# Batched score groups, later weight loads, and a re-ordered end in an attention recommender on 8 cores

## The edit

- Score groups of two steps are issued one after the other (steps 1 and 2, 3 and 4, ...).
- The gathers of steps 5 to 15 and of group 0 are let go two units earlier, that of step 4 one unit.
- The four loads of dense-layer weights wait for unit 40 instead of the first score group; the sum of two blocks of `W_top1` comes last on GpSimd.
- In step 15 unit 1 and half of unit 3 are emptied by VectorE. There the sizes go into `diag`, so that these ReLUs need only a bias.
- The middle stage's exponents come one ReLU sooner; the last scores go ahead of the sums, and one pooled set goes to another PSUM bank.
- The spreads of step 15 contract over 32 partitions instead of 128, the four strips in an order by which neighbours use other partitions, with two dummy matmuls between rows. The last pooled set follows the spreads.

```diff
--- before.py
+++ after.py
@@ -40,7 +40,7 @@
 IDX_COLS = GROUP_COL + STEPS
 
 CHUNKS = ((1,), (2,), (3,), (4, 5), (6, 7), (8, 9), (10, 11), (12, 13), (14, 15))
-CHUNK_AT = {0: ((1, 0), (3, 1)), 1: ((2, 2),), 2: ((3, 3),), 4: ((1, 4),), 6: ((1, 5),), 8: ((1, 6),), 9: ((1, 7),), 10: ((2, 8),)}
+CHUNK_AT = {0: ((1, 0), (3, 1)), 1: ((2, 2),), 2: ((3, 3),), 4: ((1, 4),), 6: ((1, 5),), 8: ((1, 6),), 9: ((1, 7),), 10: ((1, 8),)}
 
 
 
@@ -49,18 +49,21 @@
 EARLY, MIDDLE, LATE, LAST = range(len(STAGES))
 SUMMED = ((EARLY, EARLY), (MIDDLE, LATE), (LAST, LAST))
 GPB = 3
-SPACED_FROM, GATE_UNITS, GATE_STEP = 3, 1, 3
-LINES_CLEARED_AFTER, BAND_CLEARED_AFTER, PICK_MADE_AFTER, W1_ADDED_AFTER = 7, 9, 11, 13
+GATES = {3: 1, 4: 3}
+GATES.update({g: 3 * g - 10 for g in range(5, STEPS + 1)})
+LOADS_FROM_UNIT = 40
+LINES_CLEARED_AFTER, BAND_CLEARED_AFTER, PICK_MADE_AFTER = 8, 10, 12
 POOLED = STAGES[LATE][1]
 SETS = tuple((g, min(GPB, m1 - g)) for m0, m1 in (STAGES[EARLY], (STAGES[EARLY][1], POOLED)) for g in range(m0, m1, GPB))
 EARLY_SETS = sum(1 for of in SETS if of[0] < STAGES[EARLY][1])
-EARLY_SET_AT = {(13, 3): 0, (14, 2): 1, (15, 1): 2}
-SCORES_AT = {(14, 0): 12, (14, 1): 13, (15, 0): 14}
-SCORES_AT.update({(n, 1): n - 2 for n in range(2, 14)})
+SET_AHEAD_OF_SCORES, SET_BEHIND_SCORES = {(14, 0): 0, (15, 0): 2}, {(14, 1): 1}
+SCORES_AT = {(2, 3): (0,), (4, 1): (1, 2), (6, 1): (3, 4), (8, 1): (5, 6), (10, 1): (7, 8), (12, 1): (9, 10),
+             (13, 1): (11,), (14, 0): (12, 13), (15, 0): (14,)}
 FULL = (15,)
 EARLY_MAX_AT, EARLY_FOLD_AT = 12, 13
-EXP_AT = {(11, 0): EARLY, (14, 2): MIDDLE, (15, 0): LATE}
+EXP_AT = {(11, 0): EARLY, (14, 1): MIDDLE, (15, 0): LATE}
 WARM_UPS = (10, 2, 0)
+BY_VECTOR = ((15, 1),)
 
 H1, H2 = 512, 256
 K1, C1 = 3, H1 // P
@@ -169,6 +172,7 @@
         inner_ready = sem("inner_ready")
         x_ready = sem("x_ready")
         rel_ready = sem("rel_ready")
+        rel_by_vector = sem("rel_by_vector")
         fm_ready = sem("fm_ready")
         scores_done = sem("scores_done")
         own_max_ready = sem("own_max_ready")
@@ -213,10 +217,6 @@
         def chunk_of(step):
             return next(c for c, groups in enumerate(CHUNKS) if step in groups)
 
-        def gather_gate(g):
-
-            return max(1, GATE_UNITS + GATE_STEP * (g - SPACED_FROM))
-
         def halved_through(n):
             return sum(1 for k in range(n + 1) if k not in FULL)
 
@@ -224,19 +224,21 @@
 
             return DUOS * SIDES * min(n + 1, 2) + SIDES * max(n - 1, 0)
 
-        def strip(ps, c):
-            return ps[STRIP * c:STRIP * c + STRIP, :]
+        def strip(tile, c):
+            return tile[STRIP * c:STRIP * c + STRIP]
 
         def scores_ps(stage):
             return (s_ps, m_ps, m_ps, s_ps)[stage]
 
         def pool_ps(k):
-            return s_ps if k < EARLY_SETS else m_ps
+            return s_ps if k < EARLY_SETS else x_ps[:, L1_GROUP, 0, :] if k == EARLY_SETS else m_ps
 
         def steps_summed(g):
             first, last = SUMMED[g]
             return STAGES[first][0], STAGES[last][1]
 
+
+        RELS_BY_SCALAR = UNITS * STEPS - 1
 
         L1_GROUP, SPREAD_GROUPS = (UNITS * STEPS - 3) % X_GROUPS, ((UNITS * STEPS - 1) % X_GROUPS, (UNITS * STEPS - 2) % X_GROUPS)
 
@@ -262,7 +264,7 @@
             sp.dma_start(idx_in[:, :, :], ids).then_inc(ids_loaded, 16)
             sp.dma_start(params[:, :], attn_params).then_inc(params_loaded, 16)
 
-            sp.wait_ge(scores_done, 1)
+            sp.wait_ge(rel_ready, LOADS_FROM_UNIT)
             sp.dma_start(w1[:, :, :], w_top1.rearrange("(k p) n -> p k n", p=P)).then_inc(mlp_loaded, 16)
             sp.dma_start(w2[:, :, :], w_top2.rearrange("(k p) n -> p k n", p=P)).then_inc(mlp_loaded, 16)
             sp.dma_start(mlp_in[:, :], mlp_params).then_inc(mlp_loaded, 16)
@@ -315,8 +317,8 @@
             gather(last_rows[:, :], LAST_COL, ROWS, last_gathered)
             for c, groups in enumerate(CHUNKS):
                 for g in groups:
-                    if g >= SPACED_FROM:
-                        pool.wait_ge(rel_ready, gather_gate(g))
+                    if g in GATES:
+                        pool.wait_ge(rel_ready, GATES[g])
                     gather(rows[:, g, :], GROUP_COL + g, P, gathered[c])
                     if g == LINES_CLEARED_AFTER:
                         for lines in attn_lines:
@@ -329,11 +331,10 @@
                         pool.tensor_copy(pick[:, :, :, :], flat(ident[:, :], PAIR_ROWS * (STEPS - 1),
                                                                 [[P, P], [STRIP, STRIPS], [1, PAIR_ROWS], [0, P]])
                                          ).then_inc(pick_ready, 1)
-                    if g == W1_ADDED_AFTER:
-                        pool.wait_ge(mlp_loaded, 16 * 4)
-                        pool.tensor_tensor(w1_gnn[:, :], w1[:, 0, :], w1[:, 2, :], ALU.add).then_inc(w1_gnn_ready, 1)
-            pool.wait_ge(rel_ready, gather_gate(STEPS))
+            pool.wait_ge(rel_ready, GATES[STEPS])
             gather(rows[:, 0, :], GROUP_COL, P, group0_gathered)
+            pool.wait_ge(mlp_loaded, 16 * 4)
+            pool.tensor_tensor(w1_gnn[:, :], w1[:, 0, :], w1[:, 2, :], ALU.add).then_inc(w1_gnn_ready, 1)
 
         @block.tensor
         def _(pe):
@@ -374,9 +375,12 @@
                 if stage == LAST:
                     pe.wait_ge(pool_read, EARLY_SETS)
                 if n in FULL:
+                    pe.wait_ge(diag_ready, 1 + PAIR_ROWS)
                     for p in range(SIDES):
 
-                        pe.wait_ge(rel_ready, UNITS * n + UNITS - 1 if p == 0 else UNITS * n + UNITS + 1)
+                        pe.wait_ge(rel_ready, RELS_BY_SCALAR - 1 + p)
+                        if p == 1:
+                            pe.wait_ge(rel_by_vector, 2)
                         for a in range(DUOS):
                             for h in range(SIDES):
                                 mm = pe.matmul(strip(to, DUOS * h + a), diag[:, n, a, p, :], rel[:, n % SLOTS, a, p, h, :],
@@ -425,7 +429,9 @@
             def pool_set(k):
                 g0, n = SETS[k]
 
-                if k in (0, EARLY_SETS):
+                if k == EARLY_SETS:
+                    pe.wait_ge(rel_by_vector, 1)
+                elif k == 0 or k > EARLY_SETS:
                     pe.wait_ge(inv_ready, 1 if k == 0 else 2)
                 else:
                     pe.wait_ge(pool_read, k)
@@ -438,18 +444,20 @@
                                    band[:, g0 + g, :, :].rearrange("p r w -> p (r w)"), start=True, stop=True)
                 mm.then_inc(pool_done, 1)
 
-            def spread_row(r):
-
-                a, j = divmod(r, PAIR_ROWS)
-                if r == 0:
-                    pe.wait_ge(rel_ready, UNITS * STEPS + 1)
+            def spread_row(k):
+
+                j, a = divmod(k, DUOS)
+                if k == 0:
+                    pe.wait_ge(rel_ready, RELS_BY_SCALAR)
+                    pe.wait_ge(rel_by_vector, 2)
                     pe.wait_ge(exp_done, EXPS[LAST])
                     pe.wait_ge(pick_ready, 1)
 
-                if r >= 2:
-                    pe.wait_ge(last_read, r - 1)
+                if k >= 2:
+                    pe.wait_ge(last_read, k - 1)
                 for h in range(SIDES):
-                    mm = pe.matmul(spread_ps(r)[:, h, 0:HALF], pick[:, DUOS * h + a, j, :], exps[:, :], start=True, stop=True)
+                    s = DUOS * h + a
+                    mm = pe.matmul(spread_ps(k)[:, h, 0:HALF], strip(pick, s)[:, s, j, :], strip(exps, s), start=True, stop=True)
                 mm.then_inc(spread, 1)
 
             def keep_warm(bank, n):
@@ -472,13 +480,14 @@
                     for after, c in CHUNK_AT.get(n, ()):
                         if after == u:
                             turn_chunk(c)
-                    if (n, u) in EARLY_SET_AT:
-                        pool_set(EARLY_SET_AT[n, u])
-                    if (n, u) in SCORES_AT:
-                        scores(SCORES_AT[n, u])
+                    if (n, u) in SET_AHEAD_OF_SCORES:
+                        pool_set(SET_AHEAD_OF_SCORES[n, u])
+                    for of in SCORES_AT.get((n, u), ()):
+                        scores(of)
+                    if (n, u) in SET_BEHIND_SCORES:
+                        pool_set(SET_BEHIND_SCORES[n, u])
                     if n == EARLY_FOLD_AT - 1 and u == 1:
                         spread_sums(0)
-            spread_sums(1)
             scores(STEPS - 1)
 
 
@@ -487,14 +496,17 @@
 
             pe.wait_ge(w1_gnn_ready, 1)
 
-            pe.wait_ge(rel_ready, UNITS * STEPS - SIDES)
+            pool_set(EARLY_SETS)
+            spread_sums(1)
+            keep_warm(x_ps[:, L1_GROUP, 1, :], 2)
+            for k in range(QUADS):
+                spread_row(k)
+                if k > 0:
+                    keep_warm(x_ps[:, L1_GROUP, 1, :], 2)
+            pe.wait_ge(pool_read, EARLY_SETS + 1)
             for c in range(SIDES):
                 layer1(c, w1_gnn, gnn_t, True)
```

(75 more changed lines are left out.)

## What the kernel has to compute

```python
e = stack([tbl_f[ids[:, f]] for f in range(33)], axis=1)        # (512, 33, 128)
row, col = np.triu_indices(33, k=1)                             # 528 pairs
inner = e[:, row] * e[:, col]                                   # (512, 528, 128)
fm = relu(einsum('bpd,ad->bpa', inner, attn_W) + attn_b)        # (512, 528, 128)
scores = einsum('ba,bpa->bp', gnn, fm)
attn = softmax(scores, axis=1)
attn_output = einsum('bp,bpd->bd', attn, inner) * 100.0
z = concatenate([gnn, attn_output, gnn], axis=1)                # (512, 384)
h = maximum(z @ W_top1 + b_top1, 0.0)
h = maximum(h @ W_top2 + b_top2, 0.0)
y = h @ W_top3
```

## Baseline

| | before |
|---|---|
| median of 3 runs | 101.68 us (101.17 to 102.45) |
| the profiled execution | 102.13 us |
| its span, slowest core | 100.3 us (cores 98.1 to 100.3) |
| TensorE matmul busy | 92.5 us, 92% |
| VectorE busy | 80.2 us |
| ScalarE busy | 60.5 us |
| GpSimd busy | 31.7 us |
| granted TensorE clock, all cores | 1.0 |

### Profiler output for the unedited kernel

One profiled execution on the slowest core, in us unless ns is written; L12 is line 12 of the kernel. 1 busy time (PEld: TensorE's weight loads), 2 busy tenths in 40 slices (PEclk: granted clock), 3 DMA queues, 4 the chain that ended last, 5 costly groups with the idle time before them and its releaser, 6 DMA issues.

```text
span 100.3 us, 1974 instructions; the slowest of 8 cores (98.1 to 100.3 us)
## 1 busy us (share of the span) xinstructions
PE 92.5 (92%) x782; PEld 54.3 (54%) x782; DVE 80.2 (80%) x134; ACT 60.5 (60%) x101; POOL 31.7 (32%) x31
## 2 busy tenths in 40 slices
PE   3969889999969999999999999999999959989991
PEld 3944444454635464645555454656454626468880
DVE  0769399996999994999999999959992665767932
ACT  5004578868675868768786869958645765820020
POOL 2677341251993995357923400000000000000000
PEclk9999999999999999999999999999999999999999
DMA  2111101018921000110111010033100003200000
GB/s 22 27 46 32 52 0 33 26 16 237 303 85 33 26 3 26 26 26 7 29 26 26 0 33 0 18 73 49 18 0 0 0 0 50 29 11 7 0 0 0
DMA packets 4328, 3.50 MB, mean 35 GB/s; under 512 B 2812, under 2 KB 3580, under 8 KB 4320
## 3 DMA queue, kind: packets, MB, share of 16 engines
q1 hardware_dynamic: 3712, 2.20, 9.9%
q0 software_dynamic: 608, 1.18, 4.3%
HBM read 3.01 MB, written 0.35 MB: 34 GB/s over the span
## 4 chain that ended last, share of the span: by engine, by line
PE 70%; DMA 9%; DVE 7%; ACT 7%; issue 3%; another core or an unknown queue 2%; ACTq 0%
PE banks L353 47%; PE banks L388 8%; DMA rows<-in_table,idx 5%; ACT rel L565 4%; PE banks L452 4%; DVE inner L613 3%; DMA open_rows<-in_table,idx 3%; ACT attn_lines L578 3%; PE banks L422 3%; PE banks L437 2%; PE banks L486 2%; DMA idx_in<-in_ids 2%; PE banks L518 1%; DVE fm L630 1%
## 5 line engine op out<-in xcount | busy, mean ns | idle before, releaser
L353 PE MATMUL banks<-inner,params 128*64 128x264 f32 x512 | 62.8, 391 | 0.5 <-DVE inner L613 0.4
L565 ACT ACTIVATE rel<-banks,shift,size 128x528 f32<-128x528 f32 (+1 forms) x65 | 50.4, 785 | 19.8 <-PE banks L353 17.9
L353 PEld LDWEIGHTS banks<-inner,params 128*64 128x64 f32 x512 | 34.3, 136 | 24.7 <-issue 5.6
L613 DVE TENSOR_TENSOR inner<-e_t 128x1056 f32<-128x1056 f32 (+1 forms) x36 | 39.9, 1154 | 2.4 <-ACT e_t L547 2.3
L310 POOL DMA_INDIRECT rows<-in_table,idx x16 | 20.9, 1307 | 22.4 <-ACT rel L565 21.0
L630 DVE SCALAR_TENSOR_TENSOR fm<-rel,turn_sign 128x528 f32<-128x528 f32 x30 | 23.3, 806 | 1.8 <-ACT rel L565 1.7
L388 PE MATMUL banks<-fm,diag 128*32 128x264 f32 x120 | 9.8, 398 | 1.0 <-DVE fm L630 1.0
L458 PE MATMUL banks<-ident 128*128 128x128 f32 x26 | 5.1, 365 | 1.5 <-POOL ident L305 1.5
L388 PEld LDWEIGHTS banks<-fm,diag 128*32 128x32 f32 x120 | 2.4, 108 | 6.1 <-issue 4.0
L458 PEld LDWEIGHTS banks<-ident 128*128 128x128 f32 x26 | 4.7, 276 | 1.5 <-POOL ident L305 1.5
L422 PE MATMUL banks<-ident,rows 128*128 128x128 f32 x15 | 3.6, 304 | 1.2 <-DMA rows<-in_table,idx 0.8
(11 more groups left out here) (66 smaller groups left out, 46.5 us busy)
## 6 DMA issues: line engine op xcount, KB each, us to landing
w<-in_W_top SPq DMA_DIRECT2D x1, 768.0 KB, 6.9
w<-in_W_top SPq DMA_DIRECT2D x1, 512.0 KB, 7.6
rows<-in_table,idx POOLq DMA_INDIRECT x16, 3.0
band_scratch<-attn_lines SPq DMA_DIRECT2D x2, 110.2 KB
band<-band_scratch SPq DMA_DIRECT2D x4, 37.1 KB, 2.2
head<-in_head_rows SPq DMA_DIRECT2D x1, 128.0 KB, 7.6
band_scratch<-attn_lines SPq DMA_DIRECT2D x2, 61.2 KB
params<-in_attn_params SPq DMA_DIRECT2D x1, 98.0 KB, 3.3
```

The source lines that it names most:

```text
L353: mm = pe.matmul(x_ps[HALF_P * j:HALF_P * (j + 1), at % X_GROUPS, h, 0:HALF], attn_w_t[:, HALF_P * p:HALF_P * (p + 1)], inner[:, n % SLOTS ...
L565: act.activation(rel[:, n % SLOTS, a, p, of, :], x_ps[:, at % X_GROUPS, of, 0:HALF], ACT.Relu, bias=shift[:, p, c:c + 1], scale=size[:, p, ...
L613: dve.tensor_tensor(inner[:, n % SLOTS, h, q0:q0 + nq, :].rearrange("p q (i k) -> p q i k", k=HALF_HOPS), flat(e_t[:, :, :], at, [[ROWS * ...
```

## Measured

New time over old: 0.990, so faster.

The changed kernel takes 100.84 us (median of 16 runs) against 101.81 us before (16 runs). The ratio is 0.990, with a 95% interval of 0.988 to 0.992: 1.0% faster. Now and then an execution is slower, with a lower granted clock on a core, as two of the 16 after were (103.88 and 104.55 us); the ratios leave such executions out.

A forecast was written before the change was run, and what follows sets the result against it. It took TensorE to bound the kernel until the last quarter, then a ping-pong between engines from about 80 us. Terms summed to -2.8 us, less 0.3 us kept back: -2.5 us, so 99.2 us, range 97.8 to 101.2.

The forecast's parts named there:

- The stall for gathered rows goes: TensorE's stop of 0.81 us at 29.4 us should vanish, as gathers start two units earlier without weight loads beside: -0.8 us.
- Pairing: Score groups in regular steps: matmuls stay, one change-over a pair, estimated at 0.1 us, drops; five pairs, -0.5 us.
- ReLUs to VectorE: Last four ReLUs on ScalarE, 2.40 us in a row: VectorE takes 1.5 at 0.6 us each, -0.9 us.
- an earlier exponent: Middle stage: its exponent, moved ahead of one ReLU, gives perhaps another 0.3 us.
- VectorE's own list, which keeps its operations; fewer gaps there may give 0.3 us.: Tail, last score maximum to attention output, 7.15 us: VectorE's operations stay, fewer gaps may give 0.3 us.
- A reserve of 0.3 us for VectorE between maxima and folds: 0.3 us kept back from the gains because VectorE takes the moved ReLUs between maxima and folds.
- The strongest way to a slower kernel: Weight loads delay pooled sets, VectorE's ReLUs the late fold: 1.5 us of waits, pairing and tail gains gone, 102.0 us.

The follow-up runs named there:

- the front of the change alone: Kernel before plus paired score groups up to step 10, earlier gathers, later weight loads, last chunk turned one unit sooner, sum of weights last on GpSimd: 100.25 us, ratio 0.985.

## Looking back

### Why the prediction was wrong

It said 99.2 us, range 97.8 to 101.2, a gain of 2.5 us. The direction was right and the time lies in the range, but the gain was 1.0 us. The main cause is the tail, which the prediction had 0.3 us shorter and which became 1.5 us longer: with the last pooled set moved behind the spread rows and dummy matmuls between them, the first spread to the first layer matmul on the attention output takes 7.23 us instead of 5.73. With both undone and all else as changed it took 4.94 us, and the kernel 98.4 us. Ahead of the tail 2.5 us were forecast and core 0 gained 2.47, which is luck in part: it had no wait for gathered rows to lose, and pairing and the ReLUs gave more than their terms.

- **The stall for gathered rows goes, -0.8 us.** Right where there was one: four of eight cores had waited 0.38 to 1.01 us near 29 us, and none does after. The other cores had no such wait to lose.
- **Pairing, one change-over of 0.1 us a pair, -0.5 us in all.** Right in kind, too small. A pair saved 0.28 us. The Trainium skill, "TensorEngine Tiling (Array Packing)", Key Properties, says that switching the tiling mode drains the array; pairing halves the switches into and out of 32-column strips, and the trace agrees in so far as fewer switches took less time. Five pairs would be 1.4 us; with pairing alone undone the front took 0.83 us more and the kernel 0.7 us. Part of the rest went to a new wait, as TensorE now catches up with ScalarE or VectorE once near step 12, for 0.41 us; a kernel with the front of the change alone has the same wait.
- **ReLUs to VectorE, 1.5 of the last four at 0.6 us each, and an earlier exponent, -1.2 us in all.** Right in direction, and the number came out by a misreading. The four are two whole ones of 786 ns and two halves of 573 ns; VectorE took a whole one and a half, and the two that stayed, which now need only a bias, take 701 and 476 ns. ScalarE's stretch fell from 2.40 to 1.07 us, which is 1.33 where the sum had 0.9. From the first sums to the first spread core 0 gained 1.5 us (1.32 and 0.19). The rest of the change there (two more score groups paired, the last scores ahead of the sums) has its part in that; all of it is read from the traces, and no run separated it.
- **"VectorE's own list, which keeps its operations; fewer gaps there may give 0.3 us."** This step failed. VectorE had stood idle 1.14 us of the 7.15, so there were gaps to win, but the order of its list and of TensorE's changed, and a reciprocal of 0.29 us came into the stretch. It grew to 8.44 us: 6.24 us busy instead of 6.01, and 2.20 us idle instead of 1.14. Before, the last pooled set's matmuls ran while VectorE worked on row 1, and its two VectorE operations, 1.1 us, ran while TensorE spread rows 2 and 3. After, VectorE waits 0.57 us for a spread behind dummies and 1.04 us for the pooled set. From the first spread to the layer matmul it was 7.23 us; with the set alone put back it was 6.31 us, without the dummies alone 6.13 us on cores that kept their clock, and with both 4.94. The first spreads, over 32 partitions, take 0.73 us for eight instructions instead of 2.02. That the mended tail is 0.8 us shorter than that of the kernel before is likely theirs in the main; no run separated them from the rest of the new order.
- **A reserve of 0.3 us for VectorE between maxima and folds.** Not needed: the late fold and its maximum were not delayed.
- **Not foreseen at all:** the time outside the span. It is 1.8 us before and with the front alone, and 2.2 us in every kernel that has the change from step 12 on. It took 0.36 us of the gain. The new semaphore is not its cause, as a kernel without it kept the 2.2 us; the cause stays open.
- **The strongest way to a slower kernel,** weight loads beside the band loads and a late fold, did not occur: no row of the changed kernel shows TensorE waiting for a band. The 102.0 us put on it does not follow from its own terms either: 101.7 us less the 2.0 us of gains that it keeps, plus 1.5 us of waits, is 101.2 us, and 101.5 with the reserve.

Summed on core 0: -0.96 - 1.32 - 0.19 + 1.50 = -0.97 us to the layer matmul. The slowest span fell by 1.7 us in the profiled pair (100.3 to 98.6), more than core 0's 1.2, since the slow cores of before also lost their wait for rows; 0.4 us went outside the span. By the medians of 16 runs the slowest span fell by about 1.4 us (the median less 1.8 us before and less 2.2 us after), which with the 0.4 us outside gives the 1.0 us measured.

### What to carry to other kernels

Ask of a reordered tail which independent work stood in the gap between dependent steps: here the pooled set in the gap filled a wait, and the clock stayed at 1.00 on all cores, while the dummies in its place kept the clock too but delayed the next real matmul (4.94 against 7.23 us). Count an engine's list with its waits, not its operations alone: VectorE's operations grew by 0.23 us, and 1.06 us of idle time appeared between them. Look at the shapes behind a row that sums several instructions before taking its mean: the four ReLUs were two whole and two half ones. Matmuls of another tile shape are cheaper in one batch than scattered, here by 0.28 us a pair, as long as their consumer has a buffer to spare.

### What was not expected of the hardware

- Without the dummies, TensorE on four of eight cores of the profiled execution fell to 1.2 GHz toward the end, with the same order of work as on the four that kept 2.4 GHz: on core 1 and core 0 the busy time of TensorE from 86 to 88 us was 1.21 us alike, and only one of them fell. Over four executions it was three to six cores, and not always the same ones (1, 3, 5 and 7 in one, 0, 2 and 6 in another). A single look at one core would not have told.
- In the profiled execution of the changed kernel one late core decides the time: core 5, with its stall near 10 us on ScalarE and VectorE, has a span of 98.6 us, and the others 96.8 to 97.9. In two executions no core was over 97.8 us, and they took 99.89 and 99.99 us. The stall is in the kernel before as well (core 3, 1.70 us on VectorE at 11.96), and in six of the eight profiled executions, on one or two cores each; the profile names its releaser "remote", and no run told more.
- The part of the time outside the span differs by 0.36 us between kernels that differ only in their work from step 12 on.
